# Attention and ternary feed-forward block: transposes ahead of the pseudo-inverse hops, query-weight products inside the third softmax, a wider spread of the second product, landmark sums on TensorE

**Trace summary.** One profiled execution on the slowest core, in us unless ns is written; L12 is line 12 of the kernel. 1 busy time (PEld: TensorE's weight loads), 2 busy tenths in 40 slices (PEclk: granted clock), 3 DMA queues, 4 the chain that ended last, 5 costly groups with the idle time before them and its releaser, 6 DMA issues.

```text
span 1937.1 us, 30020 instructions; the slowest of 8 cores (1917.7 to 1937.1 us)
## 1 busy us (share of the span) xinstructions
PE 1635.6 (84%) x9690; PEld 800.3 (41%) x9772; DVE 1400.8 (72%) x2064; ACT 1094.3 (56%) x1634; POOL 120.0 (6%) x163
## 2 busy tenths in 40 slices
PE   3777776899977778888579898998989989999997
PEld 1343444444444443434234343443444434444432
DVE  5874656778767767777988788788787887977820
ACT  4755354777621233436677666766666666765620
POOL 1110000000010000000000100001000000000001
PEclk9998998999988889999889999999999999998877
DMA  9629443994282345548600745807547075381613
GB/s 204 165 74 198 150 152 98 218 221 145 88 179 101 107 133 160 183 152 125 89 1 1 95 63 69 89 1 93 66 66 79 14 93 66 54 81 25 64 24 44
DMA packets 61753, 195.22 MB, mean 101 GB/s; under 512 B 6656, under 2 KB 9120, under 8 KB 56224
## 3 DMA queue, kind: packets, MB, share of 16 engines
q0 software_dynamic: 27024, 69.21, 29.8%
q1 hardware_dynamic: 34576, 124.09, 20.4%
HBM read 168.11 MB, written 77.61 MB: 127 GB/s over the span
## 4 chain that ended last, share of the span: by engine, by line
PE 54%; DVE 19%; issue 12%; ACT 8%; DMA 5%; DVEq 1%; ACTq 0%; SPq 0%; POOL 0%; POOLq 0%
PE pp L909 20%; PE pp L858 15%; PE pp L782 4%; PE pp L687 3%; PE pp L756 3%; PE pp L523 3%; DVE rs L1320 2%; DVE rs L1336 2%; DMA rs<-x 2%; ACT ag L1634 2%; ACT rs L1648 1%; DMA wr<-Wv 1%; DVE rs L1314 1%; DMA wr<-w2T 1%; DMA wr<-w1T 1%
## 5 line engine op out<-in xcount | busy, mean ns | idle before, releaser
L909 PE MATMUL pp<-wr,ag 128*128 128x512 fp8e4 x2048 | 510.2, 399 | 16.1 <-ACT rs L1648 16.1
L858 PE MATMUL pp<-rs,wr 128*128 128x512 bf16 x2048 | 485.8, 386 | 21.5 <-DVE rs L1402 10.3
L909 PEld LDWEIGHTS pp<-wr,ag 128*128 128x128 bf16 x2048 | 208.6, 102 | 291.3 <-issue 110.8
L858 PEld LDWEIGHTS pp<-rs,wr 128*128 128x128 fp8e4 x2048 | 200.5, 99 | 265.5 <-issue 51.5
L1696 ACT ACTIVATE rs<-rs,cb_sb,cw_sb 128x512 f32<-128x512 f32 x256 | 194.8, 809 | 139.0 <-DVE rs L1336 138.9
L1336 DVE TENSOR_TENSOR rs<-pp,rs 128x1024 f32<-128x1024 f32 x128 | 156.4, 1222 | 130.6 <-PE pp L858 129.8
L1658 ACT ACTIVATE hx<-rs 128x512 f32<-128x512 f32 x256 | 159.8, 629 | 53.2 <-DVE rs L1320 49.4
L1634 ACT CAST ag<-rs 128x1024 bf16<-128x1024 int16 x128 | 133.7, 1045 | 91.7 <-DVE rs L1402 81.4
L1320 DVE SCALAR_TENSOR_TENSOR rs<-rs,cw_sb 128x512 f32<-128x512 f32 x256 | 180.1, 744 | 0.0
L1314 DVE SCALAR_TENSOR_TENSOR rs<-rs,cw_sb 128x512 f32<-128x512 f32 x256 | 179.7, 743 | 0.0
L1402 DVE TENSOR_TENSOR rs<-hx,pp 128x1024 int16<-128x1024 f32 x128 | 145.5, 1212 | 26.7 <-PE pp L891 26.7
(11 more groups left out here) (159 smaller groups left out, 1754.2 us busy)
## 6 DMA issues: line engine op xcount, KB each, us to landing
wr<-w1T SPq DMA_DIRECT2D x32, 1024.0 KB, 5.1
wr<-w2T SPq DMA_DIRECT2D x32, 1024.0 KB, 5.6
rs<-x SPq DMA_DIRECT2D x32, 512.0 KB, 6.2
out<-rs SPq DMA_DIRECT2D x32, 512.0 KB, 2.8
out<-x POOLq DMA_DIRECT2D x8, 2048.0 KB, 25.5
out<-bo POOLq DMA_DIRECT2D x8, 2048.0 KB, 38.4
out<-rs POOLq DMA_DIRECT2D x64, 256.0 KB, 7.7
xq_sp<-rs SPq DMA_DIRECT2D x32, 256.0 KB, 3.8
```

The costliest lines, as they stand in the source:

```text
L858: ins = pe.matmul(pb[4 + 2 * (g % 2) + j], self.w1f[:, kc * DH + hc * 128: kc * DH + hc * 128 + 128], xq[:, kc], start=(kc == 0), stop=(kc ...
L909: ins = pe.matmul(self.pb[tb], self.h2q[:, hc * TT + tb * 128: hc * TT + tb * 128 + 128], self.w2f[:, hc * D + half * 512: hc * D + half * ...
```

**Old kernel.**

- median of 3 runs: 1925.41 us (1924.51 to 1925.77)
- the profiled execution: 1938.69 us, span 1937.1 us on its slowest core
- spans of the 8 cores: 1917.7 to 1937.1 us, granted clock 0.931 to 0.942
- TensorE busy: 1635.6 us (84%)
- VectorE busy: 1400.8 us (72%)
- ScalarE busy: 1094.3 us (56%)
- chain that ended last: TensorE 54%, VectorE 19%, issue 12%, ScalarE 8%, DMA 5%

**Task.**

```python
xn = layernorm(x)                      # x: 16 x 2048 x 1024
# Nystrom attention, 16 heads of 64, 64 landmarks (means of 32 tokens)
s1 = softmax(q  @ k_l.T); s2 = softmax(q_l @ k_l.T); s3 = softmax(q_l @ k.T)
z  = s2.T / (max col sum * max row sum)
for _ in range(6):                     # pseudo-inverse of s2
    xz = s2 @ z
    z  = 0.25 * z @ (13*I - xz @ (15*I - xz @ (7*I - xz)))
attn = (s1 @ (z @ (s3 @ v))) @ Wo + bo
# feed-forward: quantised tokens, ternary weights (scale 1/mean|w|)
h   = bit_linear(xn, w1)               # 1024 -> 4096
h   = silu(depthwise_conv3(h))
out = x + attn + bit_linear(h, w2)     # 4096 -> 1024
```

**Patch.** In the third softmax the transposes of a quarter come ahead of the inverse's step on TensorE, and the copies of them (and the negated maximum that the exponentials wait for) ahead of it on VectorE; the transposes of the last pair have four banks; the products of the query weights with the landmark keys (`pe_a1`) move from behind the last pair into the quarters of pairs 6 and 7, with three of eight left behind; the copies behind them are shared anew between VectorE and ScalarE. The absolute sums begin with pair 1. In the feed-forward part the first half of the second product is spread over slices 2 to 29 instead of 2 to 24, its copies come one pair later, those of the second half two pairs of conversions earlier, and the broadcast of the quantisation scale one step earlier. The landmark sums of sequence 0 are taken by small matmuls instead of a reduction on VectorE.

```diff
-A_FROM, A_TO = 2, 25
+A_FROM, A_TO = 2, 30
+A1_STEPS = [(6, 2), (6, 3), (7, 0), (7, 1), (7, 2)]
...
@@ sp_program
-        self.sp_inv(sp, 0)
         for k in range(2, N_ABS3 + 2):
             self.sp_abs_load(sp, k)
+            if k == 2:
+                self.sp_inv(sp, 0)
@@ pe_program, block loop of sequence 0
+                self.pe_xl(pe, b - 2)
                 self.pe_ln_x(pe, 0, b - 2)
+    def pe_xl(self, pe, b):
+        S = self.S
+        pe.wait_ge(S["ln_z"], b + 1)
+        for kc in range(KC):
+            ins = pe.matmul(self.pb[7][:, kc * M + 4 * b:kc * M + 4 * b + 4],
+                            self.z2[b % 2][:, kc * 128:(kc + 1) * 128], self.sel,
+                            start=True, stop=True)
+        ins.then_inc(S["xl"], 1)
@@ pe_third_tp
+        pe.wait_ge(S["p3_exp"], 4 * g + q + 1)
         if q == 0:
-            pe.wait_ge(S["p3_exp"], 4 * (g + 1))
             if g:
                 pe.wait_ge(S["o_ev"], 2 * g)
-        if 4 * g + q:
+        if pr < NPAIR - 1 and 4 * g + q:
             pe.wait_ge(S["p3_cp"], 4 * g + q)
+    def tp_bank(self, pr, q):
+        return q if pr == NPAIR - 1 else 7
+    def pe_a1(self, pe, s, pr):
+        ...
+        for h in range(2):
+            if pr:
+                pe.wait_ge(S["a1_ev%d" % h], s * NPAIR + pr)
+            for j in range(4):
+                kc = 4 * h + j
+                ins = pe.matmul(self.pb[5 + h][:, j * 128:(j + 1) * 128],
+                                self.slot[1][:, pr * D + kc * 128:
+                                             pr * D + kc * 128 + 128],
+                                self.klbd[:, pr * 128:(pr + 1) * 128],
+                                start=True, stop=True)
+            ins.then_inc(S["a1_ps"], 1)
@@ pe_third, in a quarter and behind the last pair
+                if pr:
+                    self.pe_third_tp(pe, s, pr - 1, n4)
                 self.pe_setup(pe, s, (pr, n4))
                 if pr >= 2 and hop < 3 * ITERS:
                     self.pe_hop(pe, s, hop // 3, hop % 3)
                     hop += 1
-                if pr:
-                    self.pe_third_tp(pe, s, pr - 1, n4)
+                if (pr, n4) in A1_STEPS:
+                    self.pe_a1(pe, s, A1_STEPS.index((pr, n4)))
...
-        for pr in range(NPAIR):      # all 8 query-weight products, tp between them
-            ...
+        self.pe_a1(pe, s, 5)
+        for q in range(4):
+            self.pe_third_tp(pe, s, NPAIR - 1, q)
         self.pe_third_o(pe, s, NPAIR - 1)
+        self.pe_a1(pe, s, 6)
...
@@ the m_bc matmul of pe_ffn
-                if k == 15:
+                if k == 14:
@@ dve_program
-            self.dve_xl(ve, 0, b - LAG)
@@ dve_third, in a quarter
+                if n4 == 3:
+                    own.wait()
+                    own.inc(ve.reduce_max(self.mx3, self.mx4, axis=AX.X))
+                    ...
+                    ve.tensor_scalar(self.nmax3, self.mx3, -1.0, None, ALU.mult
+                                     ).then_inc(S["l3_nm"], 1)
+                if pr:
+                    self.dve_third_cp(ve, s, pr - 1, n4)
                 self.dve_setup(ve, s, (pr, n4))
                 if pr >= 2:
                     if hop < 3 * ITERS and hop % 3 < 2:
                         self.dve_hop(ve, s, hop // 3, hop % 3)
                     hop += 1
-                if pr:
-                    self.dve_third_cp(ve, s, pr - 1, n4)
...
@@ dve_first
-            if s == 0:
+            if s == 0 and i:
                 self.dve_stats(ve, 1, i)
...                                  # block 0's statistics follow the first maxima
@@ act_third
-                if s == 0 and n4 < 2 + pr % 2:
-                    self.act_abs(ac, pr * 5 // 2 + n4)
+                if s == 0 and pr and n4 < 3 and 3 * pr - 3 + n4 < N_ABS3:
+                    self.act_abs(ac, 3 * pr - 3 + n4)
@@ act_ffn
-                if gt and p == A_TO // 2:
+                if gt and p == A_TO // 2 - 1:
                     self.act_out(ac, gt - 1, 0)
...
                 ac.copy(self.h2q[:, p * 1024:(p + 1) * 1024], self.qa[p % 4]
                         ).then_inc(S["q_cv"], 1)
-            if gt:
-                self.act_out(ac, gt - 1, 1)
+                if gt and p == NHP - 3:
+                    self.act_out(ac, gt - 1, 1)
```

More of the change, by code:

```diff
@@ L124, in dram_tensors @@
         self.idf_d = self.host_const("idf", np.eye(128, dtype=np.float32), F32)
-        self.idb_d = self.host_const("idb", np.eye(128, dtype=BF), BF16)
+        sel = np.zeros((128, 4), dtype=BF)
+        for p in range(128):
+            sel[p, p // GRP] = 1.0
+        self.idb_d = self.host_const(
+            "idb", np.concatenate([np.eye(128, dtype=BF), sel], axis=1), BF16)
         self.eye_d = self.host_const("ideye", eye, F32)
@@ L146, in on_chip @@
         self.pbf = [p.bitcast(BF16) for p in self.pb]
-        self.idb = sb("idb_sb", 128, BF16)
+        self.idsel = sb("idb_sb", 132, BF16)
+        self.idb = self.idsel[:, 0:128]
+        self.sel = self.idsel[:, 128:132]
         self.idf = sb("idf_sb", 128, F32)
@@ L276, in sp_program @@
         S = self.S
-        sp.dma_start(out=self.idb, in_=self.idb_d).then_inc(S["idb"], 16)
+        sp.dma_start(out=self.idsel, in_=self.idb_d).then_inc(S["idb"], 16)
         for b in range(3):
@@ L648, in pe_third_tp @@
         g = s * NPAIR + pr
+        pe.wait_ge(S["p3_exp"], 4 * g + q + 1)
         if q == 0:
-            pe.wait_ge(S["p3_exp"], 4 * (g + 1))
             if g:
                 pe.wait_ge(S["o_ev"], 2 * g)
-        if 4 * g + q:
+        if pr < NPAIR - 1 and 4 * g + q:
             pe.wait_ge(S["p3_cp"], 4 * g + q)
+        tp = self.pbf[self.tp_bank(pr, q)]
         for j in range(4):
             tb = 4 * q + j
-            ins = pe.transpose(self.pbf[7][:, j * 128:(j + 1) * 128],
+            ins = pe.transpose(tp[:, j * 128:(j + 1) * 128],
                                self.p3[:, tb * 128:tb * 128 + 128], self.idb)
         ins.then_inc(S["p3_tp"], 1)
+    def tp_bank(self, pr, q):
+        return q if pr == NPAIR - 1 else 7
     def pe_third_o(self, pe, s, pr):
@@ L670, in pe_third_o @@
         ins.then_inc(S["o_ps"], 1)
+    def pe_a1(self, pe, s, pr):
+        S = self.S
+        if pr == 0:
+            pe.wait_ge(S["kbd"], 2 * (s + 1))
+            pe.wait_ge(S["w_qt"], 16 * (s + 1))
+            pe.wait_ge(S["u_ev"], ITERS * (s + 1))
+            pe.wait_ge(S["p_nx"], ITERS * (s + 1))
+        for h in range(2):
[9 more added lines that the diff above has]
+            ins.then_inc(S["a1_ps"], 1)
     def pe_third(self, pe, s):
@@ L697, in pe_third @@
                     hop += 1
-                if pr:
-                    self.pe_third_tp(pe, s, pr - 1, n4)
+                if (pr, n4) in A1_STEPS:
+                    self.pe_a1(pe, s, A1_STEPS.index((pr, n4)))
             if pr:
                 self.pe_third_o(pe, s, pr - 1)
-        pe.wait_ge(S["kbd"], 2 * (s + 1))
-        pe.wait_ge(S["w_qt"], 16 * (s + 1))
-        for pr in range(NPAIR):
[L706 to L721, removed]
+        self.pe_a1(pe, s, 5)
+        for q in range(4):
+            self.pe_third_tp(pe, s, NPAIR - 1, q)
         self.pe_third_o(pe, s, NPAIR - 1)
+        self.pe_a1(pe, s, 6)
         pe.wait_ge(S["o_ev"], 2 * NPAIR * (s + 1))
@@ L732, in pe_third @@
         ins.then_inc(S["zt_ps"], 1)
+        self.pe_a1(pe, s, 7)
         pe.wait_ge(S["zt_ev"], 2 * (s + 1))
         pe.wait_ge(S["w_o"], 16 * (s + 1))
+        pe.wait_ge(S["p3_cp"], 4 * NPAIR * (s + 1))
         for pr in range(NPAIR):
+            if pr == 2:
+                pe.wait_ge(S["a1_ev1"], NPAIR * (s + 1))
+            elif pr >= 3:
+                pe.wait_ge(S["g_ev%d" % ((pr - 3) % 2)], 4 * s + (pr - 3) // 2 + 1)
             for h in range(2):
[L737 to L745, removed]
+                ins = pe.matmul(self.g_bank(pr)[:, h * 512:h * 512 + 512],
+                                self.ztbd[:, pr * 128:(pr + 1) * 128],
+                                self.slot[0][:, pr * D + h * 512:
+                                             pr * D + h * 512 + 512],
+                                start=True, stop=True)
+            ins.then_inc(S["g_ps"], 1)
     def g_bank(self, pr):
-        return (5, 0, 2)[pr % 3]
+        return self.pp[(0, 1, 3)[pr % 3]]
     def pe_logits1(self, pe, s, i, h):
@@ L1009, in dve_landmarks @@
         ve.wait_ge(S["xl"], NB * (s + 1))
-        ve.tensor_scalar(self.xlb, self.xl, 1.0 / GRP, None, ALU.mult
+        ve.tensor_scalar(self.xlb, self.xl if s else self.pb[7], 1.0 / GRP, None,
+                         ALU.mult
                          ).then_inc(S["xlb"], 1)
@@ L1181, in dve_third_cp @@
             ve.wait_ge(S["o_ps"], g)
-        ve.tensor_copy(self.p3t[:, q * 512:q * 512 + 512], self.pbf[7][:, 0:512]
+        ve.tensor_copy(self.p3t[:, q * 512:q * 512 + 512],
+                       self.pbf[self.tp_bank(pr, q)][:, 0:512]
                        ).then_inc(S["p3_cp"], 1)
```

(56 more changed lines are left out.)

**Effect.** New time over old: 0.9493, so faster.

The kernel after takes 1827.39 us (median of 4 runs, 1824.88 to 1832.93), the kernel before 1925.13 us: a ratio of 0.9493, 95% interval 0.9481 to 0.9505. The forecast was 1874 us, in a range of 1848 to 1902, so the way was right and the gain, 98 us, is nearly twice the 51 us forecast.

What follows compares the result with a forecast made beforehand. It took the feed-forward limit to change within a tile between TensorE and VectorE, neither full. Terms of 28, 8, 8, 7 and 5 us sum to 56 us; a little off for new waits gave 1874 us, range 1848 to 1902.

Steps and rivals of the forecast that it cites:

- the feed-forward tiles: Seven feed-forward tiles with a second product: wider spread and earlier copies save 4 us a tile, 28 us in all.
- the order in the third softmax: Third softmax: the 3.13 us wait ahead of the product with v goes in about four pairs of sequence 0; 8 us.
- the term for the spread: Feed-forward tile: a pair of slices costs TensorE about 5.4 us instead of 5.9; eleven pairs save 4 us a tile.
- The tail: End of each third softmax, 13.5 us: about 6 us shorter, some 2 us paid back in pairs 6 and 7; 8 us in all.
- The absolute sums: ScalarE's 17.9 us of waiting for weight pieces ahead of the exponentials shrinks by about half: 7 us.
- The landmark sums: 19.5 us of reductions leave VectorE, but ScalarE is nearly as full in those blocks: 5 us.
- The way to slower: Feed-forward: denser TensorE gets a lower clock; 10 us more per tile ends at about 1940 us; chance of slower 0.05.
- The sign that it took from the page: Last slices of the page before: TensorE already granted a lower clock there, 0.7 to 0.8.

**Why the direction was right and the gain was twice the forecast.**

The main cause of the 98 us: TensorE waited less in three stages, which became 45.6 us (the seven feed-forward tiles) and 23.7 and 20.0 us (the two third softmaxes) shorter. In the third softmaxes a removed wait paid twice, once for itself and once for the matmuls behind it, which had run at half the clock. The forecast was 47 us short, and two of its terms account for most of that: 28 us for the feed-forward tiles, which gained 45.6, and 8 us for the order in the third softmax, which was worth 28.0.

**The feed-forward: right mechanism, one term left out of the sum.** The prediction took 4 us a tile for the wider spread of the second product's first half, over slices 2 to 29 in place of 2 to 24 (a pair of slices at 5.4 us in place of 5.9), named the earlier copies as taking most of a wait of 1.2 us and more at a tile's start, and then counted 4 us a tile for both. That last step failed: the sum had nothing for the copies. With the narrow spread put back alone, the seven tiles took 25.2 us longer, 3.6 us a tile, so the term for the spread was well sized. With the copies and the broadcast alone put back late, they took 20.2 us longer, 2.9 us a tile. The two add up to 45.4 of the 45.6 us.

TensorE's waits in a tile show where this comes from (of the 48.6 us that the seven tiles gained on core 7, 36.7 us are idle time of TensorE). Before, TensorE stood 5.7 us ahead of the transposes for VectorE's last maximum, and 1.8 us at the tile's start for ScalarE's copies of the second half. After, both are 0.0, and a new wait of 2.1 us stands ahead of the second half, for the copies of the first half. With the narrow spread put back the 5.7 us return and the 2.1 us go: 3.6 us net, which is the measured worth of the spread. So the prediction had the worth of the spread about right, but from the pace of the pairs, and without having read either of these two waits. With the copies put back late the 1.8 us at the tile's start return; the rest of the 2.9 us is busy time of TensorE, 0.4 to 2.1 us more for the same matmuls in the nine tiles read. What the earlier broadcast gives by itself is not shown: with it late, VectorE waited 1.85 us ahead of the quantisation instead of 1.21.

**The order in the third softmax: waits priced below their own length, without the matmuls behind them, and mainly in sequence 0.** The prediction gave 8 us for both sequences, from a wait of 3.13 us ahead of the product with v in four pairs of sequence 0, and less in sequence 1 because VectorE also rounds weights there. With the old order alone put back, the stages took 12.2 and 15.8 us longer. Three steps failed. First, four waits of 2.8 to 3.7 us on core 7 make 12.8 us in sequence 0 alone, and 3.9 us of them were left after the change, so the waits by themselves were worth more than 8 us. Second, behind each of these four waits the first logits of the next pair took 3.4 to 3.6 us in place of 1.89, and behind two of them the product with v took 1.87 us in place of 1.05. This is TensorE's 1.2 GHz level against its 2.4 GHz level: the granted clock was 0.50 while the slow ones of the first two pairs ran and 1.00 in the fast ones of the kernel after, and over the two stages on core 7 it was 0.89 and 0.84 before, 0.99 and 0.93 after. The row that the prediction had read on core 2 has 1.05 us for the product itself; the slow matmuls stand one step further on. In sequence 0 TensorE's busy time fell by 13.2 us for the same matmuls. That the clock costs time, and is not hidden behind VectorE, was shown in the kernel before: with 520 useless matmuls in TensorE's waits and nothing else changed, it ran at a ratio of 0.9932 (0.9905 to 0.9959), the stages 6.9 and 5.9 us shorter. Third, sequence 1 gained no less: the waits ahead of the product with v were 3.1 to 4.8 us there in five pairs on core 7, and they ended on VectorE's copies because these stood behind the inverse's steps, not because VectorE was full: it was busy 123.49 of 181.80 us. The first of the five, core 7, before:

```profile
584.26 1.86 PE L666 MATMUL pp<-hx,rs 128*128 128x128 bf16 x16 [4.67 <-DVE rs L1182]
586.77 3.57 PE L687 MATMUL pp<-hx,ag 128*128 128x512 bf16 x8 [0.65 <-ACT rs L1547]
```

The Trainium skill says in the page "TensorE: Matmul & The Clock Gate", section "Loop structure matters more than you think": "Whether your matmuls stay warm is determined by **your loop nest**". The trace agrees, with 3.6 us in place of 1.89 for the same eight matmuls behind a wait. The long wait in that section's example is one for a DMA, and a VectorE copy out of PSUM is marked there as harmless, in a loop where the next matmuls follow immediately. Here TensorE waited 3.13 us for such a copy, and ran at a granted clock of 0.50 behind it.

**The tail: right, as far as shown.** The prediction had the tail of a sequence, from the last pair's transposes to the products with the output weights, some 6 us shorter, and with 2 us for the products in pairs 6 and 7 a gain of 4 us a sequence. In sequence 0 on core 2 that stretch took 13.5 us before and 6.5 us after. With all query-weight products behind the last pair again the stages took 6.4 and 5.8 us longer, but six of them then queue for two banks, which cost 3.7 us in sequence 0; the transposes' four banks and the shared copies were not undone by themselves.

**The absolute sums: right.** 7 us were forecast; put back alone, they cost 8.3 us, all in sequence 0. ScalarE's wait for weight pieces in the first 205 us went from 17.9 to 8.7 us on core 2, the forecast half, and was 17.1 us with the sums put back. In that run TensorE paid for it at one place: a wait of 5.29 us for the exponentials, and logits of 3.57 us in place of 1.89 behind it.

**The landmark sums: about right, though not undone by themselves.** 5 us were forecast, and the first stage went from 139.2 to 134.5 us. The later place of the first statistics in the first softmax of sequence 0, a stage now 2.6 us shorter, was not undone by itself either.

**The way to slower did not come.** It said that a denser TensorE would be granted a lower clock in the feed-forward part. On core 7 the first of the seven tiles ran at 0.89 before and 0.92 after, the other six at 0.96 to 0.97 before and 0.99 to 1.00 after. The sign that it took from the page, 0.7 to 0.8 in the last slices, was one of two cores of that execution: on cores 2 and 3 the last stage took 106 us, on the other six 94.

**What to carry to other kernels.**

When a wait of some 3 us on TensorE goes away, price the matmuls behind it as well: look at their durations right behind the wait and further on, and add the difference. Where a wait can't be removed, a few dozen matmuls on a constant in a free bank can pay for themselves; they did here. And when a sum names two effects at different points of a loop, keep both terms: here the wider spread and the earlier copies added up to 45.4 of 45.6 us. Before two waits of like length are called the same wait, look where they stand: 1.8 us before and 2.1 us after were two.

**What the runs showed of the hardware that was not expected.**

Useless work on TensorE made the kernel faster: 520 matmuls of 128x128 (2.40 us for 40) took the kernel before from 1922.17 to 1928.20 us down to 1909.84 to 1915.46 us. In the same run the eight first logits of a pair took 1.89 us behind a short wait of 0.32 us and 3.57 us behind one of 6.32 us. And the kernel with TensorE's higher busy share, 87% in place of 84%, was granted the higher mean clock, 0.965 to 0.969 over the cores in place of 0.931 to 0.942.
